# GpSimd's part of the set-up in another order: constants first, two items of K taken in turn, roots right behind

**Trace summary.** One profiled execution on the slowest core, in us unless ns is written; L12 is line 12 of the kernel. 1 busy time (PEld: TensorE's weight loads), 2 busy tenths in 40 slices (PEclk: granted clock), 3 DMA queues, 4 the chain that ended last, 5 costly groups with the idle time before them and its releaser, 6 DMA issues.

```text
span 1121.8 us, 26574 instructions
## 1 busy us (share of the span) xinstructions
PE 934.6 (83%) x9056; PEld 551.7 (49%) x9056; DVE 945.8 (84%) x2077; ACT 798.2 (71%) x1506; POOL 640.2 (57%) x974
## 2 busy tenths in 40 slices
PE   5836999898998889989898889988897598989990
PEld 2412444444444444444444444444444486978880
DVE  5968899998999989988898989998897489765658
ACT  1326888897888869888897878889697133567870
POOL 4653445454554685677554776768758147044577
PEclk9959999999999989999999999999999699998995
DMA  5624998999988969998999969999889533557784
GB/s 189 115 54 81 155 188 147 185 196 176 197 151 168 170 127 162 181 197 161 177 171 157 169 121 161 167 174 172 133 146 176 203 103 112 158 162 214 207 242 133
DMA packets 501040, 181.24 MB, mean 162 GB/s; under 512 B 458279, under 2 KB 491303, under 8 KB 500906
## 3 DMA queue, kind: packets, MB, share of 16 engines
q1 hardware_dynamic: 493128, 160.36, 73.7%
q0 software_dynamic: 6144, 16.79, 5.5%
q10 hardware_dynamic: 1634, 2.39, 0.6%
HBM read 39.10 MB, written 27.13 MB: 59 GB/s over the span
## 4 chain that ended last, share of the span: by engine, by line
DVE 26%; PE 24%; POOL 12%; issue 12%; DMA 12%; ACT 10%; SPq 3%; ACTq 1%; POOLq 0%; DVEq 0%
DVE hmax L876 18%; PE banks L533 10%; DMA pT<-words 6%; ACT words L1272 6%; PE banks L703 3%; POOL pU L1450 3%; DMA xn<-y_rows,choose 2%; DMA y_rows<-pU 2%; POOL x_rows L1541 2%; PE banks L557 2%; PE banks L711 2%; PE banks L493 2%; PE banks L564 1%; PE banks L675 1%; DVE words L1166 1%
## 5 line engine op out<-in xcount | busy, mean ns | idle before, releaser
L1272 ACT ACTIVATE words<-banks,nbias,sq 128x1024 uint8<-128x1024 f32 x512 | 614.3, 1206 | 130.9 <-PE banks L533 111.7
L876 DVE TENSOR_REDUCE hmax<-banks 128x1 f32<-128x512 f32 x1024 | 645.1, 682 | 54.5 <-PE banks L533 51.6
L533 PE MATMUL banks<-arena,qT 128*128 128x512 bf16 x2048 | 550.7, 387 | 63.6 <-DVE hmax L876 48.2
L533 PEld LDWEIGHTS banks<-arena,qT 128*128 128x128 bf16 x2048 | 172.5, 98 | 299.6 <-DVE hmax L876 176.6
L1450 POOL CAST pU<-pT 128x1024 bf16<-128x1024 uint8 x256 | 264.3, 1040 | 59.1 <-PE banks L564 27.3
L557 PEld LDWEIGHTS banks<-arena,pT 128*128 128x128 f16 x2048 | 102.9, 96 | 107.7 <-ACT x2T L1286 19.2
L557 PE MATMUL banks<-arena,pT 128*128 128x16 bf16 x2048 | 116.1, 170 | 46.9 <-ACT x2T L1286 11.8
L1443 POOL TENSOR_TENSOR nb_t<-umax,sq 128x2 f32<-128x2 f32 x128 | 24.9, 195 | 216.1 <-DVE umax L881 215.4
L559 PE MATMUL banks<-v_corr,minus_offset 128*128 128x16 f16 x1024 | 101.2, 169 | 0.0
L1272 ACT ACTIVATION_READ_ACCUMULATOR words<-banks,nbias,sq 128x1 f32 x512 | 100.6, 197 | 0.0
L559 PEld LDWEIGHTS banks<-v_corr,minus_offset 128*128 128x128 f16 x1024 | 83.7, 97 | 20.0 <-issue 1.5
(11 more groups left out here) (301 smaller groups left out, 1040.3 us busy)
## 6 DMA issues: line engine op xcount, KB each, us to landing
arena<-in_experts SPq DMA_DIRECT2D x33, 384.0 KB, 4.7
pT<-x_rows SPq DMA_DIRECT2D x95, 128.0 KB
y_rows<-pU SPq DMA_DIRECT2D x95, 128.0 KB
pT<-words SPq DMA_TRANSPOSE x256, 4.0
x_rows<-zero_rows SPq DMA_DIRECT2D x16, 256.0 KB, 3.1
xn<-in_ctxT ACTq DMA_DIRECT2D x4, 512.0 KB, 7.3
out_y<-x_sb SPq DMA_DIRECT2D x16, 128.0 KB, 1.8
x_sb<-in_x SPq DMA_DIRECT2D x1, 1920.0 KB, 14.4
```

What stands on the lines that cost most here:

```text
L533: return nc.tensor.matmul(out, qT[:, t % QR, h, :], kT[:, h // 2, k0:k0 + 512], start=True, stop=True)
L876: nc.vector.tensor_reduce(hmax[:, u % MR, m:m + 1], bank(j % 3), AX.X, ALU.max).then_inc(max_out, 1)
L1272: nc.scalar.activation(out, banks[:, b0:b0 + 2, :].rearrange("p m (n o) -> p (m n) o", o=1), ACT.Exp, bias=nbias[:, u % MR:u % MR + 1], sc ...
```

**Old kernel.**

| | us |
|---|---|
| median of 3 runs | 1114.2 (1113.41 to 1119.46) |
| the profiled execution: time, span | 1123.12, 1121.8 |
| busy in the span: VectorE, TensorE, ScalarE, GpSimd | 945.8, 934.6, 798.2, 640.2 |
| mean granted TensorE clock of the span | 0.945 of full speed |

**Task.**

```python
# x, ctx: 16 x 128 rows of 256; 16 heads of 16
def fq_sym(x, axis):                       # round to 255 steps of max/127, scale back
    s = max(max(abs(x), axis) / 127, 1e-8)
    return clip(round(x / s), -127, 127) * s

h = layernorm(x)
q = fq_sym((h @ Wq + bq) / sqrt(16), axis=-1)
k, v = split(ctx @ Wkv + bkv)
k, v = fq_sym(k, axis=-1), fq_sym(v, axis=keys)
attn = fq_unsigned(softmax(q @ k.T))
x = x + tanh(g_xattn) * ((attn @ v) @ Wp + bp)
x = x + tanh(g_ffn) * experts_top4(layernorm(x))
```

**Modification.**

`gpsimd_split_k` is split into its three steps. The late constants are made behind the first constants, ahead of item 0. From item 2 on the steps go in the order scale of item n, last subtraction of item n - 1, first subtraction of item n. The last subtraction of item 7 is followed at once by the reciprocal roots. No instruction is added or removed.

```diff
--- before.py
+++ after.py
@@ -1397,16 +1397,21 @@
             nc.gpsimd.memset(choose[:], SENT).then_inc(fillers, 1)
             nc.gpsimd.memset(top4[:], SENT).then_inc(fillers, 1)
 
-        def gpsimd_split_k(n):
+        def gpsimd_full_k(n):
             b = n % 2
-            x, hi, mid, lo = (quant[b], *(k4[:, b, :, :, j, :] for j in range(3)))
             pool.wait_ge(item_whole, n + 1)
             pool.wait_ge(item_mid, n - 1)
-            nc.gpsimd.tensor_tensor(kfull[b], x, sk[:, b].unsqueeze(3).broadcast_to([P, 2, H, HD]), ALU.mult).then_inc(item_full, 1)
+            nc.gpsimd.tensor_tensor(kfull[b], quant[b], sk[:, b].unsqueeze(3).broadcast_to([P, 2, H, HD]), ALU.mult).then_inc(item_full, 1)
+
+        def gpsimd_rest_k(n):
+            b = n % 2
             pool.wait_ge(item_hi, n + 1)
-            nc.gpsimd.tensor_tensor(x, kfull[b], hi, ALU.subtract).then_inc(item_rest, 1)
+            nc.gpsimd.tensor_tensor(quant[b], kfull[b], k4[:, b, :, :, 0, :], ALU.subtract).then_inc(item_rest, 1)
+
+        def gpsimd_cut_k(n):
+            b = n % 2
             pool.wait_ge(item_mid, n + 1)
-            nc.gpsimd.tensor_tensor(lo, x, mid, ALU.subtract).then_inc(item_cut, 1)
+            nc.gpsimd.tensor_tensor(k4[:, b, :, :, 2, :], quant[b], k4[:, b, :, :, 1, :], ALU.subtract).then_inc(item_cut, 1)
 
         def gpsimd_query(t):
             s = Slots()
@@ -1427,11 +1432,18 @@
 
         def gpsimd_setup():
             gpsimd_constants()
-            gpsimd_split_k(0)
+            gpsimd_late_constants()
+            gpsimd_full_k(0)
+            gpsimd_rest_k(0)
+            gpsimd_cut_k(0)
             run_all(gpsimd_query(0))
-            for n in range(1, NI):
-                gpsimd_split_k(n)
-            gpsimd_late_constants()
+            gpsimd_full_k(1)
+            gpsimd_rest_k(1)
+            for n in range(2, NI):
+                gpsimd_full_k(n)
+                gpsimd_cut_k(n - 1)
+                gpsimd_rest_k(n)
+            gpsimd_cut_k(NI - 1)
             gpsimd_rstd(slice(1, NT), 1)
 
         def gpsimd_bias(u):
```

**Predicted.** The prediction took the 65 us ahead of attention as bounded by GpSimd's chain with ScalarE over K's items, then its constants and roots. Terms of -2.5 + 2 + 0 to 0.5 summed to nothing: 1114.0 us, range 1110.0 to 1117.5.

**Effect.** New time over old: 0.9953, so close to no change.

| | before | after |
|---|---|---|
| median, us (11 runs each) | 1119.6 (1113.41 to 1124.21) | 1111.84 (1110.65 to 1117.87) |
| ratio, 95% interval | | 0.9953 (0.9931 to 0.9974) |
| span of the profiled execution | 1121.8 | 1110.1 |

The kernel is faster by 0.47%, about 5.3 us of 1119.6, with an interval of 2.9 to 7.7. More runs of the kernel before brought its median from 1114.2 to 1119.6, so the ratio and not the difference to 1114.2 is what the change is worth. The two medians lie 7.8 us apart; the ratio is the figure to go by, as a second series of 12 runs of the changed kernel repeats it (0.9952).

A forecast was written before the change was run, and what follows sets the result against it.

The forecast's parts named there:

- The main cause: Start of attention: VectorE no longer stops for the roots before its first query, starting at 70.2 instead of 72.75, gaining 2.5 us.
- 2 us lost at the start: Program start: the 2.61 us memset of words runs beside VectorE's first query normalisation at 12.81, making it about 2 us later.
- Transposes that land no sooner: Loop over K's items: expected to stay near 4.6 us an item, so the transposes into kT land no sooner.
- both limits of the turns: K loop: a cast awaits the transposes of two items before, 8.71 growing to about 9.0 us; VectorE awaits a later last step.
- the 1.44 us that an item could have saved: K loop: two waits of about 0.7 us each could vanish, taking an item from 4.64 to 3.2 us.
- up to 0.5 us of loss: Third term of the prediction's sum, 0 to 0.5 us, beside -2.5 and 2.
- its own 0.14 us an item: K loop: the round trip of about 9.0 us for two items gives 4.5 us an item, against 4.64 before.
- the 0.5% that the prediction allowed: Whole kernel: time within 0.5% of before, chance 0.88; faster by over 0.5% 0.06, slower by over 0.5% 0.06.

**Why the prediction of no change was wrong in its sum.**

- **The main cause, named rightly and sized rightly.** VectorE stopped at the start of attention until GpSimd had made its constants and then the reciprocal roots. The change makes the constants ahead of the items of K, and the stop is gone. The prediction took 2.5 us for it; it measured 2.63 in the two first profiles (3.23 us from the first maximum to the normalisation of the next query before, 0.60 after). With the constants alone moved ahead, and the items one by one as before, that stretch is 0.61 and the kernel takes 0.9958 of its time (0.9927 to 0.9988). With only the items in turn it is 3.18, and the ratio is 0.998 (0.9948 to 1.0013). By the traces the gain hangs mainly on the constants' place; the intervals of the two ratios overlap, so the times alone don't tell the two parts apart.
- **The step that failed most: 2 us lost at the start.** The prediction let the 2.6 us memset of words run from about 12.2 us and hold VectorE's normalisation of the first query, which starts the chain at 12.8. That took 0.43 us instead of 0.40, and K's first projection came 0.1 us later (13.91 instead of 13.81). The mechanism was right and its time wrong: the prediction summed GpSimd's small steps by what they took when VectorE was idle. Beside VectorE's work on the biases two of them took 0.55 and 0.97 us instead of 0.20 and 0.22, and the memset began at 13.42, behind the normalisation. With the memset moved 1.4 us ahead the normalisation took 1.97 us, and K's first projection came 1.54 us later. The Trainium skill, "SBUF — State Buffer", section "SBUF: two separate sides", calls the ports that VectorE and GpSimd share an exclusive lock: of a GpSimd operation and a VectorE operation in a 2-port mode (which takes the shared ports besides its own) or with two SBUF inputs, the one that starts first keeps it for the whole instruction, and two SBUF inputs block only a GpSimd operation that reads SBUF. The trace agrees: beside VectorE's two-input operations on the biases (1.01 us each) GpSimd's two steps that read were stretched to 0.55 and 0.97, while the memset moved ahead ran its 2.66 us beside one of them unhindered, and then held the normalisation until 0.15 us past its own end. That the normalisation runs in a 2-port mode is not shown, only that it was held.
- **Transposes that land no sooner: wrong by 1 to 1.4 us.** The prediction saw both limits of the turns: an item's cast waits for the transposes of the item two before, and VectorE waits for that item's last subtraction. It put two items at 9.0 us, and they measured 9.15 and 8.53, against 9.58 and 9.28 before. So the 1.44 us that an item could have saved shrank to little, as said. But the prediction then added up to 0.5 us of loss instead of taking its own 0.14 us an item, and item 7, the last one, behind which no next scale stands, kept its old steps. Item 7's last step came 1.35 us sooner, 1.2 without the slightly earlier start; with the turns alone 1.4, by the same correction; and 1.0 when the full change is held against the constants alone (62.47 against 63.63, with item 0 at 21.28 against 21.43). All these are executions in which TensorE came to its full pace on K by 21 us. In the second execution of the changed kernel it did so only at 29.5, and item 7's last step ended at 66.61; no run shows the old order with so late a pace, so what the turns gain or cost there is not known.
- **The sum.** 2.6 from the wait, 1.0 to 1.4 from the turns and 0.1 lost at the start give 3.5 to 3.9 us; the runs say 5.3 (2.9 to 7.7). The prediction's sum was -2.5 + 2 + 0 to 0.5. Its wrong 2, its loss of up to 0.5 and its missing 1.0 to 1.4 are the difference.
- **Luck in the time.** The predicted 1114.0 us (1110.0 to 1117.5) held because it was counted from 1114.2, the median of the first three runs. Counted from 1119.6, the median of eleven, the same sum says 1119.4, and the range, shifted with it to 1115.4 to 1122.9, does not hold the measured 1111.84. Only the 0.47% lies within the 0.5% that the prediction allowed, and its interval (0.26 to 0.69%) reaches beyond.
- **What stays open.** The two first profiles differ by 11.7 us, of which 4.40 stand at the start of attention and 6.4 in attention. Most of the latter are falls of TensorE's granted clock to half (1.2 of 2.4 GHz; 0.50 in the rows of 167 to 170 us) that the kernel before had at 165, 255 and 505 us: the tiles with them took 1.5, 1.8 and 2.7 us longer than the changed kernel's. In a second execution of the same program the first two were gone and attention took 5.1 us less. Seven executions were profiled. Three had the roots late: the two of the kernel before, and one with only the turns, which had two falls of its own, at 210 and 255 us. They took 801.1, 796.0 and 798.6 us in attention, from the query of tile 1 to the last reciprocal. The four with early roots (two of the changed kernel, one with the constants alone, one with the memset earlier) had no fall between 120 and 380 us and took 794.8, 794.3, 795.2 and 797.5. The two groups overlap. Whether an earlier start makes such falls rarer, which would bring the traces' 3.5 to 3.9 nearer to the runs' 5.3, can't be told from seven profiles.

**What to carry to other kernels.**

An engine that idles at the start of a program is a good place for constants, but the instructions beside them count: here a memset moved by 1.4 us cost 1.5 us, because it held a VectorE instruction on the chain. When steps are taken in turn over two buffers, write down the round trip through every buffer first (last step, transpose, next cast): it turned 1.4 us an item into 1.0 to 1.4 for all eight. And a sum of small terms should have every term checked by what its neighbours do at that time, not by its length elsewhere.

**What the runs showed of the hardware that had not been expected.**

The same program did not set out alike each time. TensorE's projections of K came to their pace (1.13 instead of 2.08 us for four matmuls) at 20 us in one execution of the changed kernel and behind 29.5 in another, which put the start of attention 4.1 us later; for the kernel before it was 21 and 25.5 us, and 1.1 us. The granted clock stood at 1.00 in the profile's rows all that time, so here the lengths of the matmuls tell more than that column. In the late start of the changed kernel the chain ran through TensorE and VectorE instead of GpSimd; whether the changed order depends more on such a start is not shown. And a single profile of this kernel carries some 5 us of attention that another one doesn't, as much as the change is worth; behind attention, where nothing was changed, the seven profiles differ by up to 7.7 us (244.4 to 252.0). Landmarks in the stage that was changed say more than the span.
